# Reordered work around the FP8 feed-forward of a four-layer gated cross-attention stack

### Which function is being tuned?

```python
x = x + jnp.tanh(g_xattn[2]) * _L2_xattn_ref(_layernorm(x, axis=-1), ctx_1024, ctx_1024, mask_1x1xSxS2_ik1, ...)
x = x + jnp.tanh(g_ffn[2]) * _L2_ffn_ref(_layernorm(x, axis=-1), L2_ffn_weight, L2_ffn_bias)
x = x + jnp.tanh(g_xattn[3]) * _L3_xattn_ref(_layernorm(x, axis=-1), ctx_1024, ctx_1024, mask_Bx1x1xS2_fk0, ...)
...
def _L2_ffn_ref(input, weight, bias):
    FP8_MAX = 448.0
    def quant_fp8(x):
        amax = jnp.max(jnp.abs(x)).astype(jnp.float32)
        scale = jnp.minimum(FP8_MAX / jnp.maximum(amax, 1e-12), FP8_MAX)
        x_fp8 = jnp.clip(x * scale, -FP8_MAX, FP8_MAX).astype(jnp.float8_e4m3fn)
        return (x_fp8, 1.0 / scale)
    w_fp8, w_scale = quant_fp8(weight)
    x_fp8, x_scale = quant_fp8(x2d)
    acc = jnp.matmul(x_fp8.astype(jnp.float32), w_fp8.astype(jnp.float32).T)
    out2d = (acc * (x_scale * w_scale) + bias).astype(jnp.bfloat16)
    ...
```

### Which lines change?

The Newton refinement of the norm (6, 3) moves from VectorE to GpSimd. The FP8 quantisation clips from below in an operation of its own, and the reciprocal of the scale is made right behind the scale. In `ffn2`, ScalarE and TensorE handle the input of attention 3's batch b - 2 in front of the FP8 batch b, for b = 2 and 3, and `queries(1)` stands in front of the product of batch 3 and of all scores. VectorE reads the low part of batch 1's queries after maximum 4 in place of 3. `last_of_ffn2`, the residual and statistics of batch 3, moves from the end of `ffn2` into the step k = -1, one piece behind each of batch 1's first maxima, and the first two scores of batch 1 move to c = 6, in front of the turning of batch 0's maxima.

```diff
--- before.py
+++ after.py
@@ -51,8 +51,6 @@
 
 HEADS = (1, 2, 3)
 def units_of(l, k, c):
-    if l == 3 and k == -1:
-        return [(1, u) for u in (range(3 * c - 24, min(3 * c - 21, 10)) if c >= 8 else ())]
     if l in HEADS and k == -1:
         return [(1, u) for u in (range(2) if c == 6 else range(3 * c - 22, min(3 * c - 19, 10)) if c >= 8 else ())]
     if k == -1 and c > 5:
@@ -288,7 +286,7 @@
             + [(4, 0), (5, 0), (4, 1), (4, 2), (5, 1), (4, 3), (5, 2), (5, 3)] \
             + [(n, b) for n in range(6, 9) for b in range(B)]
 
-        OWN = [(0, 0), (0, 1), (4, 0), (5, 0)] + [(2, 0), (2, 1), (6, 3), (7, 0)]
+        OWN = [(0, 0), (0, 1), (4, 0), (5, 0)] + [(2, 0), (2, 1), (7, 0)]
         SHIFTED = [(n, b) for n in (1, 2) for b in range(B)] + LN_ORDER[4 * B:6 * B] + [(7, b) for b in range(B)]
         BY_POOL = [m for m in LN_ORDER if m not in OWN]
         def shift_count(m): return [k for k in SHIFTED if (k in OWN) == (m in OWN)].index(m) + 1
@@ -695,7 +693,7 @@
                         split_experts(gH, gL, 0)
                     if l == 2 and k == 1:
                         split_experts(uH, uL, 1)
-                    if k >= 1 and (l in (0, 1) or k < B):
+                    if k >= 1 and (l < 3 or k < B):
                         refine((2 * l + (l > 1) + 1, k - 1))
                         if l == 0:
                             shift((1, k - 1))
@@ -949,19 +947,18 @@
                 act.wait_ge(w8T_ps, 1)
                 act.activation(w8T[:, :], ps[:, 5, 0:64].bitcast(BF16), ACT.Copy).then_inc(w8T_ready, 1)
                 for b in range(B):
+                    if b >= 2:
+                        xT_one(b - 2)
                     if b == 2:
-                        xT_one(0)
                         q_one(0)
                     act.wait_ge(x8T_ps, b + 1)
                     if b >= 2:
                         act.wait_ge(f2_ps, b - 1)
                     act.activation(x8T[:, b % 2, :], ps[:, 4, 0:256].bitcast(BF16), ACT.Copy).then_inc(x8T_ready, 1)
-                    if b == 1:
-                        normalise_out((7, 0))
-                normalise_out((7, 1))
-                xT_one(1)
-                q_one(1)
-                normalise_out((7, 2))
+                    if b == 3:
+                        q_one(1)
+                    if b >= 1:
+                        normalise_out((7, b - 1))
 
             def ffn3():
                 def weights_out(b):
@@ -1046,20 +1043,21 @@
                 link(dve.tensor_scalar(w[1].bitcast(I32), w[0].bitcast(I32), EXP_BITS, None, ALU.bitwise_and))
                 dve.tensor_scalar(w[1], w[1], 1.0, 1.5 * 2.0 ** 22, ALU.max, ALU.mult).then_inc(z_steps, 1)
 
-            def amax_to_scale(src, s):
+            def amax_to_scale(src, s, inv):
 
                 link(dve.tensor_scalar(src, src, 1e-12, None, ALU.max))
                 link(dve.reciprocal(s, src))
                 link(dve.tensor_scalar(s, s, 448.0, 448.0, ALU.mult, ALU.min))
+                link(dve.reciprocal(inv, s))
 
             def quant8(src, dst, s, w):
 
                 v = lambda k: qw[:, k, 0:w]
                 link(dve.tensor_scalar(v(0), src, s, 448.0, ALU.mult, ALU.min))
+                link(dve.tensor_scalar(v(0), v(0), -448.0, None, ALU.max))
                 link(dve.tensor_scalar(v(1).bitcast(I32), v(0).bitcast(I32), EXP_BITS, None, ALU.bitwise_and))
                 link(dve.tensor_scalar(v(1), v(1), 2.0 ** -6, 1.5 * 2.0 ** 20, ALU.max, ALU.mult))
-
-                link(dve.scalar_tensor_tensor(out=v(0), in0=v(0), scalar=-448.0, in1=v(1), op0=ALU.max, op1=ALU.add))
+                link(dve.tensor_tensor(v(0), v(0), v(1), ALU.add))
                 return dve.tensor_tensor(dst, v(0), v(1), ALU.subtract)
 
             def keys_and_values(l):
@@ -1085,8 +1083,7 @@
 
             def quantise_weight8():
                 dve.wait_ge(am_w_all, 1)
-                amax_to_scale(am[:, 3:4], am[:, 5:6])
-                link(dve.reciprocal(am[:, 12:13], am[:, 5:6]))
+                amax_to_scale(am[:, 3:4], am[:, 5:6], am[:, 12:13])
                 quant8(w8[:, :], w8b[:, :], am[:, 5:6], P).then_inc(w8_done, 1)
                 dve.wait_ge(w8_done, 1)
 
@@ -1455,6 +1452,8 @@
                                 piece_of_ffn0(B - 1, u)
                             if l == 2 and k == -1:
                                 piece_of_ffn1(B - 1, u)
+                            if l == 3 and k == -1:
+                                last_of_ffn2(u)
                         if c == 3 and 0 <= k and k + 2 < B:
                             q_rest(k + 2)
                         if c == 3 and k >= 1:
@@ -1468,8 +1467,6 @@
                     if 0 <= k < B:
                         normalise(l * B + k, 0)
                     if k == B and l in (1, 2):
-                        if l == 2:
-                            refine_own((6, B - 1))
                         normalise_batch(2 * l + 1, B - 1)
                         if l == 2:
                             amax(B - 1)
@@ -1536,7 +1533,8 @@
                 dve.tensor_reduce(am[:, 0:1], am[:, 8:8 + B], AX_X, ALU.max).then_inc(am_part, 1)
                 dve.wait_ge(am_ps, 1)
                 link(dve.tensor_reduce(am[:, 2:3], ps[:, 3, 0:P], AX_X, ALU.max))
-                amax_to_scale(am[:, 2:3], am[:, 4:5])
+                amax_to_scale(am[:, 2:3], am[:, 4:5], am[:, 0:1])
+                link(dve.tensor_tensor(am[:, 6:7], am[:, 0:1], am[:, 12:13], ALU.mult))
 
                 def residual(b):
                     xs = x[:, b * TPB:(b + 1) * TPB, :]
@@ -1558,8 +1556,6 @@
                            x8b[:, :, :].rearrange("p t d -> p (t d)"), am[:, 4:5], S).then_inc(x8_done, 1)
                     dve.wait_ge(x8_done, b + 1)
                 quantised(0)
-                link(dve.reciprocal(am[:, 0:1], am[:, 4:5]))
-                link(dve.tensor_tensor(am[:, 6:7], am[:, 0:1], am[:, 12:13], ALU.mult))
                 quantised(1)
                 residual(0)
                 quantised(2)
@@ -1569,10 +1565,8 @@
                 residual(2)
                 for u in range(4 * TPB):
                     maximum(0, u // G, u % G)
-                    if u == 3:
+                    if u == 4:
                         q_rest(1)
-                for p in range(6):
-                    last_of_ffn2(p)
 
             def ffn3():
                 def residual(b):
@@ -1995,8 +1989,9 @@
                 pe.transpose(ps[:, 3, 0:P], am[:, 0:1].to_broadcast([P, P]), ident[:, :]).then_inc(am_ps, 1)
                 pe.wait_ge(w8T_ready, 1)
                 for b in range(B):
+                    if b >= 2:
+                        turn_input(b - 2)
                     if b == 2:
-                        turn_input(0)
                         queries(0)
                     pe.wait_ge(x8_done, b + 1)
                     if b >= 1:
@@ -2004,19 +1999,17 @@
                     for i in range(TPB):
                         ins = pe.transpose(ps[:, 4, i * 64:(i + 1) * 64].bitcast(BF16), x8b[:, i, :], identb[:, :])
                     ins.then_inc(x8T_ps, 1)
+                    if b == 3:
+                        queries(1)
                     pe.wait_ge(x8T_ready, b + 1)
                     if b >= 2:
                         pe.wait_ge(f2_read, b - 1)
                     for i in range(TPB):
                         ins = pe.matmul(ps[:, 6 + b % 2, i * D:(i + 1) * D], x8T[:, b % 2, i * P:(i + 1) * P], w8T[:, :], start=True, stop=True)
                     ins.then_inc(f2_ps, 1)
-
-                turn_input(1)
                 for u in range(4 * TPB):
                     scores(0, u // G, u % G)
                     fill(1)
-                    if u == 1:
-                        queries(1)
 
             def ffn3():
                 def gate_up(n, b, e):
```

### What did one profiled run look like?

How to read it: one execution, slowest core, us unless ns; L and a number is a source line. 1 busy time by engine, 2 the same in 40 slices (tenths; PEclk the granted TensorE clock), 3 DMA queues, 4 the chain that set the end, 5 groups by cost and what they waited for, 6 DMA issues and landing times.

```text
span 788.2 us, 10161 instructions
## 1 busy us (share of the span) xinstructions
PE 628.6 (80%) x3016; PEld 390.0 (49%) x3016; DVE 531.7 (67%) x1384; ACT 325.8 (41%) x627; POOL 277.7 (35%) x550
## 2 busy tenths in 40 slices
PE   5767876647899999898688881588887888999997
PEld 3423433435765564564334440243444666777885
DVE  8774657998762553478526648782467988998664
ACT  3042564324234344264153440315355455555553
POOL 5342346201250322125440720330232445545463
PEclk9896998768899999799899995597798999999999
DMA  8864422002214323002354330225300233433332
GB/s 263 188 180 125 85 59 56 2 0 67 68 38 130 100 31 95 0 28 68 107 149 147 59 80 0 68 70 148 100 5 1 90 98 97 126 91 119 110 121 67
DMA packets 67989, 67.71 MB, mean 86 GB/s; under 512 B 25119, under 2 KB 48223, under 8 KB 67552
## 3 DMA queue, kind: packets, MB, share of 16 engines
q1 hardware_dynamic: 61326, 64.61, 29.5%
q10 hardware_dynamic: 6610, 2.47, 1.2%
HBM read 50.29 MB, written 17.60 MB: 86 GB/s over the span
## 4 chain that ended last, share of the span: by engine, by line
PE 36%; DVE 23%; POOL 13%; issue 12%; DMA 7%; ACT 4%; SPq 3%; ACTq 1%; POOLq 0%; DVEq 0%
POOL sg L724 10%; PE ps L1809 7%; PE ps L1789 5%; PE ps L1749 5%; DVE mraw L1364 4%; PE ps L1975 2%; PE ps L1966 2%; DMA QG<-q_parts 2%; PE ps L1711 2%; PE ps L1694 2%; DMA v_parts<-vs 2%; DMA q_parts<-loT 1%; PE ps L1728 1%; PE ps L1793 1%; PE ps L1792 1%
## 5 line engine op out<-in xcount | busy, mean ns | idle before, releaser
L1364 DVE TENSOR_REDUCE mraw<-ps 128x4 f32<-128x308 f32 x256 | 116.0, 476 | 77.1 <-PE ps L1749 32.0
L816 ACT ACTIVATE PT<-ps 110x512 f32<-110x512 f32 x192 | 111.2, 595 | 136.5 <-PE ps L1789 63.7
L1749 PE MATMUL ps<-KG,QG 98*128 98x308 f32 x256 | 108.2, 443 | 44.8 <-DVE mraw L1364 25.3
L724 POOL TENSOR_TENSOR sg<-sg,cb 128x512 f32<-128x512 f32 x64 | 84.7, 1325 | 75.9 <-ACT sg L990 75.6
L1789 PE MATMUL ps<-QG,KG 128*110 128x512 f32 x192 | 91.9, 497 | 12.4 <-ACT PT L816 10.6
L1749 PEld LDWEIGHTS ps<-KG,QG 98*128 98x128 f32 x256 | 53.3, 212 | 88.9 <-DVE mraw L1364 59.9
L590 POOL TENSOR_TENSOR nt<-nhv,rs 128x4 f32<-128x4 f32 (+1 forms) x78 | 17.1, 219 | 156.3 <-DVE rs L1106 130.8
L1809 PE MATMUL ps<-PT,VN 128*18 128x512 f32 x512 | 71.3, 630 | 0.0
L1596 DVE TENSOR_TENSOR ps<-ps,sg 128x512 f32<-128x512 f32 x72 | 50.3, 698 | 31.0 <-POOL sg L724 27.9
L1789 PEld LDWEIGHTS ps<-QG,KG 128*110 128x110 f32 x192 | 34.3, 182 | 54.5 <-ACT PT L816 44.3
L990 ACT ACTIVATE sg<-ps 128x512 f32<-128x512 f32 x72 | 43.1, 599 | 42.5 <-PE ps L2038 42.1
(11 more groups left out here) (308 smaller groups left out, 1429.9 us busy)
## 6 DMA issues: line engine op xcount, KB each, us to landing
cb<-c_parts SPq DMA_DIRECT2D x64, 256.0 KB, 3.3
QG<-q_parts SPq DMA_DIRECT2D x48, 256.0 KB, 3.9
KG<-k_parts SPq DMA_DIRECT2D x48, 154.0 KB, 3.0
q_parts<-hiT SPq DMA_DIRECT2D x14, 256.0 KB, 2.0
q_parts<-loT SPq DMA_DIRECT2D x14, 256.0 KB, 2.0
k_parts<-kmH SPq DMA_DIRECT2D x16, 154.0 KB, 2.3
k_parts<-kmL SPq DMA_DIRECT2D x16, 154.0 KB, 2.6
VN<-v_parts SPq DMA_DIRECT2D x16, 144.0 KB, 2.6
```

The costliest lines, as they stand in the source:

```text
L724: pool.tensor_tensor(sg[:, n % 3, :], sg[:, n % 3, :], cb[:, k % CRING, :], ALU.mult).then_inc(sc_done, 1)
L816: act.activation(PT[0:w, q % PTR, :], ps[0:w, 4 + q % 2, :], ACT.Exp, scale=SCALE[l]).then_inc(exp_done, 1)
L1364: dve.tensor_reduce(mraw[:, n % 2, i, g * HG:(g + 1) * HG], ps[:, u % 2, 0:GK].rearrange("p (h k) -> p h k", k=K), AX_X, ALU.max).then_inc ...
L1749: ins = pe.matmul(o, QG[0:KS, n % 3, g, q], KG[0:KS, n % 3, g, :], start=True, stop=l not in (1, 2))
```

### How fast was the old version?

| | |
|---|---|
| median of 3 runs | 789.62 us (787.54 to 790.21) |
| the profiled execution, its span | 790.21 us, 788.2 us |
| TensorE matmul busy | 628.6 us (80%) |
| VectorE busy | 531.7 us (67%) |
| ScalarE busy | 325.8 us (41%) |
| GpSimd busy | 277.7 us (35%) |
| one `maximum` (L1364) | 476 ns mean, x256 |
| chain that ended last | PE 36%, DVE 23%, POOL 13%, issue 12%, DMA 7%, ACT 4% |

### What happened to the run time?

Run time went up by 0.70%.

The changed kernel takes 794.93 us (median of 5 runs, 792.27 to 795.2) against 789.62 us before. The ratio of the runs is 1.0070, with a 95% interval of 1.0045 to 1.0096: slower by 0.70%, or 5.3 us by the medians. The ratio rests on five runs of each kernel; those of before went from 785.99 to 792.66 us. In the later runs beside the experiments the kernel before had medians of 792.18 us (35 runs) and 792.66 us (19 runs), and the changed kernel was not run beside them. So 5.3 us may be too much: against those medians its 794.93 us are 2.8 and 2.3 us more.

What follows compares the result with a forecast made beforehand. One serial chain, mostly on VectorE, was taken to bound this part: 3.6 us of added operations plus 2.2 for order made 5.8, plus 1.2 for pieces made 7.0 us; predicted 796.6 us, range 792.5 to 801.0.

Steps and rivals of the forecast that it cites:

- the sum of 7.0 us: End of third attention to head of fourth: 5.8 us for batch 1's scores plus 1.2 us for the six pieces.
- the term for the order: Low part of batch 1's queries: reordered TensorE work and five maxima in place of four delay it 2.2 us.
- the trip of the queries through DRAM: Low part's DRAM trip ends last ahead of batch 1's scores, so they move by the same 5.8 us.
- Refinement on GpSimd: Norm (6, 3), moved from VectorE: 1.65 us more, some 1.8 us with the handovers.
- Two tiny operations ahead of the quantisation: They now stand ahead of the first FP8 quantisation on the serial chain, adding 0.4 us.
- Three clipping passes: Three added passes, about 0.46 us each with gap, stand ahead of batch 1's residual: 1.4 us.
- Six pieces of batch 3's residual and statistics between batch 1's maxima: Fourth attention: their 3.2 us leave the QG wait; VectorE's gaps take about two thirds, adding another 1.2 us.
- The strongest way to no loss: Early queries keep QG on time, passes hide behind GpSimd and ScalarE: 788.5 us; chances: faster 0.04, within 0.3% 0.07.
- the sum (3.6 us): Batch 1's norm comes about 3.6 us later: refinement 1.8, two tiny operations 0.4, clipping passes 1.4 us.

### Why was the prediction right, and where a step was not?

The changed kernel takes 794.93 us against 789.62 us; 796.6 us had been predicted, with a range of 792.5 to 801.0. The direction and the main cause were right, the sum of 7.0 us was too large by 1.7 us, and one term was right in size for a wrong reason, which is luck. Of the 1.7 us, 0.65 lie in the term for the order and 0.4 in the trip of the queries through DRAM; most of the rest was given back behind the first turned score, where the sum ended.

The main cause is that the change makes one serial chain 3.5 us longer: from the last residual of the third attention through the FP8 quantisation to the queries of the fourth. With the arithmetic alone put back (refinement of one norm on VectorE, lower clip fused, reciprocal later) the first turned score of the fourth attention came 60.18 us behind that residual, in the changed kernel 63.62 us, before 57.61 us. The first SiLU of the last feed-forward came 136.33 us behind it, in the changed kernel 141.09 us, and 137.21 and 135.55 us in two profiles of before. With the order of work alone put back these two were 62.82 and 140.41 us. The times of the whole kernels do not separate the two: the ratio to before was 1.0012 (0.9982 to 1.0043) with the arithmetic put back and 1.0022 (0.9986 to 1.0058) with the order put back.

- **Refinement on GpSimd, predicted 1.8 us.** The three Newton steps of the norm ahead of the FP8 feed-forward move from VectorE to GpSimd. From the residual to the reduction behind the norm it took 7.92 us (485.35 - 477.43) against 6.23 us (479.06 - 472.83): 1.69 us. Right.
- **Two tiny operations ahead of the quantisation, predicted 0.4 us.** From that reduction to the first quantising pass it took 2.74 against 2.35 us: 0.39 us. Right. Where they stood before, behind the first quantisation, they cost nothing: VectorE waited 0.45 us for TensorE right behind them, and in the changed kernel, without them, it waits 0.84 us there.
- **Three clipping passes, predicted 1.4 us.** Each quantisation of a batch clips in a pass of its own. Batch 1's statistics came 30.11 us behind the residual, and 26.64 us with the arithmetic put back. Of these 3.47 us the two terms above leave 1.39 us, three times 0.46. Right.
- **Order, predicted 2.2 us.** Batch 1's queries are made ahead of all scores of batch 0, and VectorE reads their low part behind five maxima in place of four. It was read 5.02 us later than before, of which 3.47 are the chain; 1.55 us are the order's. With the arithmetic put back it was still 1.44 us later. With the feed-forward's order alone put back the first turned score came 1.14 us earlier. The term was mis-sized. By the traces, TensorE began the product of these queries 3.51 us behind the start of their norm's last step on ScalarE, against 4.14 us before, 0.6 us earlier, and this stood against the later maxima; it was not tried alone.
- **Batch 1's scores move by the same time as its low part, predicted 5.8 us.** They moved by 4.64 us. The low part came 5.02 us later, and from its start to the first score 8.14 us passed in place of 8.52. Why this trip through DRAM was 0.38 us shorter is open.
- **Six pieces of batch 3's residual and statistics between batch 1's maxima, predicted 1.2 us.** The stretch from batch 1's first score to the first turned score did gain 1.37 us, but not by them; here the step failed, and that its size came out was luck. With the pieces put back in front of it the stretch took 10.50 in place of 10.59 us. A reading behind the term was off too: before, the pieces did not run wholly inside the wait for the queries. That wait ended at 521.22 and the pieces at 522.34, so the first maximum of batch 1 already stood behind them. The rest, 1.28 us, goes with TensorE's clock: the granted clock was 0.71 of full speed (2.4 GHz) in this stretch, with and without the pieces, and 0.81 in both profiles of before. With TensorE kept busy by filling matmuls while it waited for the queries, the clock was 1.00 and the same pieces passed in 9.38 us. No run has the pieces out and the clock at 1.00, so that they cost next to nothing is shown at the low clock alone. TensorE had been idle for 2.41 us in one piece ahead of the stretch, against 1.12 and 0.96 us before, with one short matmul between. The Trainium skill (TensorE: Matmul & The Clock Gate, section "Part 1: The HAM clock gate") says that the throttled state is the default and activity releases it; by that rule the filling matmuls keep the clock up, and the trace agrees, 1.00 against 0.71. Idle time alone does not explain the length of the low stretch: with the order put back TensorE was idle for only 1.11 and 0.62 us there, and the clock was 0.69.
- **Nothing given back later.** The sum ended at the first turned score. That came 6.0 us later than in the first profile of before, and 6.6 us later than in the second. The first SiLU of the last feed-forward came only 3.9 and 5.5 us later, so 2.1 and 1.1 us were given back between the two. Part of it lies between the low parts of batches 2 and 3, where the same 72 matmuls passed in 17.92 us in the changed kernel, at a granted clock of 1.00, and in 22.73 and 19.14 us in the two profiles of before, at 0.69 and 0.91. That the clock did it was read from the traces, and not tried.

```profile
533.82:556.55 22.73, 19.24 (x72) 9.04 (x72) 6.91 (x15) 10.82 (x22) 1.21 (x1) 0.69 0.55 166
```

```profile
544.43:562.35 17.92, 13.77 (x72) 5.90 (x72) 6.64 (x16) 10.99 (x23) 2.07 (x4) 1.00 0.68 201
```

(The first is the kernel before, the second the changed one: stretch, length, busy us and counts of PE, PEld, DVE, ACT and POOL, granted clock, DMA share, GB/s.)

The strongest way to no loss had been that the added passes hide behind the other engines. They did not: 3.47 us on VectorE were 3.44 us at the first turned score.

Three things stay open. But for the one with the filling matmuls, every edited kernel stayed at the low clock longer than the two profiles of before, even with the order of before; which difference sets its length was not isolated. The parts do not add up either: with the filling matmuls the first SiLU came 137.46 us behind the residual, 3.6 us earlier than in the changed kernel, and with the arithmetic put back 4.8 us earlier, while the whole loss there is 3.9 to 5.5 us. And the single parts differ by less in total time than its intervals are wide, so their shares rest on the stretches of single profiles.

### What carries over to other kernels?

Where one engine's short operations form a chain and no other work fills the time, price every pass at its distance to the next start and add them up: here the sum (3.6 us) was right to 0.1 us. An operation that stands in front of a wait for another engine can be free: two tiny ones were, until they moved ahead of the quantisation. And before time between two matmuls is put down to the engine that reads them, compare the granted clock of the stretch: work taken from VectorE bought 0.1 us in this stretch, and work added to an idle TensorE 1.2 us.

### What did the runs show of the hardware?

The same stretch of TensorE's instructions took different times in different kernels, and the longer ones had the lower clock: 9.22 us at a clock of 0.81 (the kernel before, twice), 10.50 at 0.71 (batch 3's residual put back), 11.19 at 0.69 (all of the order put back). That what stands ahead of the stretch can raise the clock is shown by the filling matmuls: 1.00 in place of 0.71. One score took 0.41 us at the high clock and 0.82 us at the low one.

GpSimd's refinement of one norm depends on what VectorE does beside it. While VectorE stood idle in the changed kernel, a small multiplication took 0.20 us; while VectorE ran its quantising passes, the same line took up to 0.62 us, and it ended at 511.66, 0.06 us behind VectorE's pass:

```profile
482.81 0.20 POOL L591 TENSOR_TENSOR rs<-rs,nt 128x4 f32<-128x4 f32 x1
...
510.91 0.69 DVE L1061 TENSOR_TENSOR x8b<-qw 128x512 bf16<-128x512 f32 x1
...
511.04 0.62 POOL L591 TENSOR_TENSOR rs<-rs,nt 128x4 f32<-128x4 f32 x1
```

The Trainium skill (SBUF — State Buffer, section "SBUF: two separate sides") says that VectorE and GpSimd share one pair of ports, and that an instruction of VectorE with two inputs in SBUF and one of GpSimd that reads SBUF exclude each other: the one that starts first holds the pair for its whole length, and the other is blocked. L1061 has two such inputs, and the rows above agree, with 0.62 against 0.20 us, but no run here took the port itself apart.
